# Reordering the prologue and the ScalarE and VectorE queues of a fused perceiver layer

## The chip, the cores and the metric

One core of a Trainium2 chip runs the whole kernel in one launch. The metric is the device time in microseconds (us); lower is better. The engines have short names in the profile: PE is TensorE's matmul, PEld its weight load, DVE is VectorE, ACT is ScalarE, POOL is GpSimd, SP is SyncE, which here only issues DMAs and waits for semaphores.

## The reference

A layer of three residual steps on `x` of shape (2, 128, 256), in float32:

```
x = x + xattn(layernorm(x), ctx)    # 16 heads, 8 key heads of 128, 2 x 2048 keys of width 128
x = x + attn(layernorm(x))          # causal, 16 heads in 4 groups, 128 keys
x = x + ffn(layernorm(x))           # shared expert and 16 experts of width 128, top 2
```

The change touches only the first step. In it `q = x @ Wq`, `k = ctx @ Wk`, `v = ctx @ Wv`, `softmax(q k / sqrt(128) + mask) v` and the projection by `Wo`.

## The kernel before

**Work.** The keys are never projected. For each key head `g` of eight (a "group" below) the kernel computes `q` for both batch rows and the two query heads (`q_project`, L581), turns `Wk` (`wk_transpose`, L575) and folds it into `q` (`q_fold`, L593), so that the scores are products of the folded `q` with the transposed context `ctxT`. Every float32 operand is split in a rounded "hi" part, made by ACT, and a "lo" rest, made by DVE or POOL; each product is three matmuls (`product`, L551: hi by lo, lo by hi, hi by hi).

**Prologue.** SP loads `x`, the first `Wq` and `Wk`, and the context in eight chunks of 256 KB (`load_ctx`, L291), with the mask of 256 KB for each batch half between them. DVE and POOL do the first layernorm. PE turns each context chunk by four 128x128 transposes (`ctx_chunk`, L558); ACT copies the hi part out (L979), DVE makes the lo part (L1312). `busy` (L673) issues matmuls on a tile of ones whose result nobody reads.

**A group.** Eight beats on PE (`beat`, L644), each with one `score` (L599: six matmuls of 512 columns, a half row of scores for one batch and one head). DVE adds the mask and takes the minimum (`mask_pair`, L1349), and when both halves of a row are there ACT takes the exponential (`exp_row`, L1043). DVE turns two rows of probabilities in 32x32 blocks (`turn`, L1371), SP's DMAs move the blocks to their places (`move_blocks`, L312), ACT rounds them (`p_round`, L1049), POOL makes the rest (`rest_p`, L432), and PE multiplies them with the context in the next group (`attend`, L614). The sum `oT` goes through `Wv` (`y_project`) and `Wo` (`out_project`, L634), with ACT's `yT_copy` (L1065) and DVE's `yT_rest` (L1386) between these two, and DVE adds the result to `x` (`add_out`, L1389). There are two of these units in a group, one for each batch half; "odd" below is the unit of the second half, which is finished in the group after, "even" that of the first half.

**Order.** Nothing is planned at run time: the order on each engine is the order of the program, and a wait for a semaphore holds everything behind it on that engine. For a middle group the two orders that matter are

```
DVE before: mask 0, fold_rest(g,1), add_out(even), denominators, oT_rest(odd), mask 1, mask 2,
            yT_rest(odd), q_rest, wkT_rest, mask 3, turn 0, turn 1, mask 4, oT_rest(even),
            add_out(odd), denominators, mask 5, fold_rest(g+1,0), mask 6, yT_rest(even), mask 7, turn 2, turn 3
ACT before: ... exp_row 0, yT_copy(odd), q_copy, wkT_copy, p_round(0,3), wq_round, exp_row 1, o_round,
            p_round(1,0), p_round(1,1), oT_copy, p_round(1,2), fold_copy, yT_copy(even), exp_row 2,
            p_round(1,3), exp_row 3
```

PE does `q_project` and `wk_transpose` for the next group behind score 1, `out_project(odd)` behind score 3, `q_fold` behind score 5 and `out_project(even)` behind score 7. `wk_transpose(g+1)` waits for `fold_rest(g,1)`, since both use one PSUM bank.

Of the kernel before, what the change touches and what calls it, by code (L numbers as in the profile page):

```python
# [13 lines left out]
P = 128  # L14
# [16 lines left out]
def perceiver_layer(nc, x, ctx_tokens, key_mask, xq_w, xk_w, xv_w, xo_w, sq_w, skv_w, sd_w,  # L31
                    gate_w, expert_bias, sh_gate_w, sh_up_w, sh_down_w, ex_gu_w, ex_down_w, out):
    B, T, H = x.shape
    _, KEYS, VIS = ctx_tokens.shape
# [6 lines left out]
    CH = 512  # L41
# [37 lines left out]
    with ExitStack() as stack:  # L79
# [188 lines left out]
        def _(sp):  # L268
# [30 lines left out]
            load_ctx(0)  # L299
            load_ctx(1)  # L300
            load_mask(0)
            for c in range(2, B * NCH):
                load_ctx(c)
# [92 lines left out]
        def _(pool):  # L396
# [65 lines left out]

            pool.wait_ge(xn_ready, B)
# [86 lines left out]
        def _(pe):  # L550
# [122 lines left out]
            def busy(count):  # L673

                for _ in range(count):
                    pe.matmul(Q_BANK[:, 0:P], ones[:, 0:P], ones[:, 0:P], start=True, stop=True)

            pe.matmul(Q_BANK[:], ones[:, 0:P], ones[:], start=True, stop=True)
            busy(3)
            xn_transpose(0, 0, X_BANK[0])  # L680
            busy(1)
            xn_transpose(1, 0, X_BANK[1])
            wk_transpose(0)
            ctx_chunk(0)
# [3 lines left out]
            ctx_chunk(1)  # L688
# [4 lines left out]
            for m in range(BEATS):  # L693
# [10 lines left out]
                if m == 7:  # L704
                    q_fold(1)
# [270 lines left out]
        def _(act):  # L976
            act.preload_act_table(ACT.Exp)

# [93 lines left out]
            def group(g, wq_on, fold_on, out_on, last=False):  # L1072
# [8 lines left out]
                if out_on:  # L1081
                    yT_copy(2 * (g - 2) + 1)
# [3 lines left out]
                p_round(g - 1, 0, 3)  # L1086
                if wq_on:
                    wq_round(g + 2)
# [8 lines left out]
                yT_copy(2 * (g - 1))  # L1097
                exp_row(g, 2)
                p_round(g - 1, 1, 3)
                if not last:  # L1100
                    exp_row(g, 3)
# [6 lines left out]
            wq_round(0)  # L1108
            for b in range(B):
                xnT_copy(b, 0, X_BANK[b])  # L1110
            wkT_copy(0)
            ctx_chunk(0)
            ctx_round(0)
            q_copy(0)
            ctx_chunk(1)
            ctx_chunk(2)
            fold_copy(0, 0)
            ctx_chunk(3)
# [171 lines left out]
        def _(dve):  # L1290
# [108 lines left out]
            def group(g, fold_on, out_on, last=False):  # L1399

                mask_pair(g, 0)
                fold_rest(g, 1)
                if out_on:
                    add_out(2 * (g - 2), 2 * (g - 2), 0)
                denominators(2 * (g - 1), 0)
                if out_on:
                    oT_rest(2 * (g - 2) + 1, O_BANK[1], 1)
                mask_pair(g, 1)
                mask_pair(g, 2)
                if out_on:  # L1410
                    yT_rest(2 * (g - 2) + 1)
                if fold_on:
                    q_rest(g + 1)
                    wkT_rest(g + 1)
                mask_pair(g, 3)
# [69 lines left out]
            for b in range(B):  # L1485
                xnT_rest(b, 0, X_BANK[b])
            wkT_rest(0)
            ctx_chunk(0)
            q_rest(0)
            ctx_chunk(1)  # L1490
            ctx_chunk(2)
            fold_rest(0, 0)
            ctx_chunk(3)
# [257 lines left out]
```

## Time and profile before

| what | value |
|---|---|
| time, median of 3 runs (lowest to highest) | 354.51 us (353.88 to 354.74) |
| time of the profiled execution | 353.88 us |
| its span, first to last instruction | 352.1 us |
| PE, PEld busy | 93%, 84% |
| DVE, ACT, POOL busy | 79%, 66%, 70% |
| cross attention with its prologue | about 0 to 240 us |

The profile gives busy time as a share of the span and shows the span in 40 slices; PE is at nine tenths or more in nearly every slice from the eighth on. The trace behind it has the start and the length of every instruction, the idle time of its engine just before it, and what ended that idle time.

### The profile page before, as it was taken

What the parts mean: (1) busy time and instruction counts of PE and PEld (TensorE: products, weight loads), DVE (VectorE), ACT (ScalarE), POOL (GpSimd) and SP (SyncE); (2) the same over time, 40 slices, a digit from 0 to 9 for tenths busy, and PEclk for the clock granted to TensorE, in tenths of its full rate; (3) what the DMA queues carried; (4) which work ended last, traced back from release to release, by engine and by line L of the source; (5) the groups of instructions that cost most, each with busy time, mean ns of one, the idle gap of its engine ahead of it and who ended that gap; (6) DMA issues with size and microseconds to landing.
All of it is one profiled execution on the core that took longest, in us unless ns stands there. A gap on an engine that the chain in (4) does not pass through costs nothing.

```text
span 352.1 us, 6886 instructions
## 1 busy us (share of the span) xinstructions
PE 329.0 (93%) x2231; PEld 297.1 (84%) x2231; DVE 278.7 (79%) x472; ACT 231.5 (66%) x410; POOL 244.9 (70%) x150
## 2 busy tenths in 40 slices
PE   6875699999999999999999999998989999888996
PEld 4664599999999999999999988997878897588995
DVE  4599877988988989889889889735568844579997
ACT  4487577687677777777767687973246675257762
POOL 4839499599599599599598499778154868434550
PEclk9999989999999999999999999999999999999999
DMA  7705886886895895895795796693034040403630
GB/s 199 243 25 132 203 194 150 204 198 140 205 205 129 206 206 126 207 207 126 179 203 118 169 218 171 161 314 94 8 89 151 0 149 4 149 14 90 189 112 31
DMA packets 33332, 52.07 MB, mean 148 GB/s; under 512 B 5792, under 2 KB 23328, under 8 KB 33312
## 3 DMA queue, kind: packets, MB, share of 16 engines
q1 hardware_dynamic: 33312, 51.82, 58.9%
q8 instruction: 10, 0.16, 0.2%
q14 instruction: 10, 0.08, 0.1%
HBM read 20.08 MB, written 0.26 MB: 58 GB/s over the span
## 4 chain that ended last, share of the span: by engine, by line
PE 69%; DVE 8%; POOL 7%; issue 5%; ACT 4%; SPq 3%; DMA 3%; DVEq 0%; POOLq 0%; ACTq 0%
PE bank L554 11%; PE bank L555 11%; PE bank L556 10%; PE pair L554 10%; PE pair L556 10%; PE pair L555 10%; POOL pT L417 3%; POOL ctx_lo L417 3%; SPq L262 3%; DMA ctx_raw<-in_ctx_dram 2%; POOL ctxT_lo L417 2%; PE bank L801 1%; PE pair L793 1%; PE bank L832 1%; DVE resid L1680 1%
## 5 line engine op out<-in xcount | busy, mean ns | idle before, releaser
L417 POOL TENSOR_TENSOR pT<-pT,pT_hi 128x1024 fp32r<-128x1024 f32 x60 | 143.0, 2409 | 38.7 <-ACT pT_hi L1056 38.5
L1046 ACT ACTIVATE probs<-probs,lowest 128x2048 f32<-128x2048 f32 x32 | 64.2, 2007 | 23.6 <-DVE lowest L1366 23.5
L1056 ACT ACTIVATE pT_hi<-pT 128x1024 fp32r<-128x1024 f32 x60 | 61.6, 1052 | 16.2 <-DMA pT<-blocks 14.1
L555 PE MATMUL bank<-pT,ctx_hi 128*128 128x256 f32 x240 | 69.0, 288 | 0.0
L554 PE MATMUL bank<-pT_hi,ctx_lo 128*128 128x256 f32 x240 | 68.7, 286 | 0.0
L556 PE MATMUL bank<-pT_hi,ctx_hi 128*128 128x256 f32 x240 | 68.4, 285 | 0.0
L554 PE MATMUL pair<-ctxT_hi,qk_lo 128*128 128x512 f32 x128 | 51.7, 404 | 5.7 <-DVE qk_lo L1322 2.5
L1366 DVE CUSTOM_DVE_ANT_0 probs<-pair,mask_bias,lowest 128x1024 f32<-128x1024 f32 x32 | 41.0, 1281 | 12.7 <-PE pair L556 11.8
L556 PE MATMUL pair<-ctxT_hi,qk_hi 128*128 128x512 f32 x128 | 50.4, 394 | 0.0
L555 PE MATMUL pair<-ctxT_lo,qk_hi 128*128 128x512 f32 x128 | 50.3, 393 | 0.0
L554 PEld LDWEIGHTS bank<-pT_hi,ctx_lo 128*128 128x128 f32 x240 | 45.7, 191 | 1.5 <-POOL pT L417 0.5
L555 PEld LDWEIGHTS bank<-pT,ctx_hi 128*128 128x128 f32 x240 | 45.6, 190 | 1.0
L556 PEld LDWEIGHTS bank<-pT_hi,ctx_hi 128*128 128x128 f32 x240 | 46.1, 192 | 0.0
L417 POOL TENSOR_TENSOR ctx_lo<-ctx_raw,ctx_hi 128x512 fp32r<-128x512 f32 (+1 forms) x19 | 31.2, 1651 | 21.0 <-ACT ctx_hi L1258 18.8
L1366 DVE CUSTOM_DVE_ANT_0 probs<-pair,mask_bias 128x1024 f32<-128x1024 f32 x32 | 38.5, 1204 | 6.9 <-PE pair L556 6.9
L1377 DVE STREAM_TRANSPOSE blocks<-probs 128x2048 f32<-128x2048 f32 x16 | 36.4, 2306 | 0.0
L1377 DVE STREAM_TRANSPOSE ctx_raw<-probs 128x2048 f32<-128x2048 f32 x14 | 31.9, 2306 | 1.2 <-POOL ctx_lo L417 1.2
L554 PEld LDWEIGHTS pair<-ctxT_hi,qk_lo 128*128 128x128 f32 x128 | 24.2, 189 | 10.3 <-DVE ctxT_lo L1316 2.7
L556 PEld LDWEIGHTS pair<-ctxT_hi,qk_hi 128*128 128x128 f32 x128 | 24.2, 189 | 5.5
L417 POOL TENSOR_TENSOR ctxT_lo<-blocks,ctxT_hi 128x1024 fp32r<-128x1024 f32 (+1 forms) x12 | 22.0, 1843 | 8.8 <-DVE ctxT_hi L1462 8.3
L555 PEld LDWEIGHTS pair<-ctxT_lo,qk_hi 128*128 128x128 f32 x128 | 24.3, 190 | 3.1
L1396 DVE SCALAR_TENSOR_TENSOR resid<-bank,rden,resid 128x256 f32<-128x256 f32 x32 | 15.4, 481 | 7.0 <-PE bank L556 6.5
(236 smaller groups left out, 810.8 us busy)
## 6 DMA issues: line engine op xcount, KB each, us to landing
pT<-blocks SPq DMA_DIRECT2D x128, 128.0 KB, 2.3
pT<-ctx_raw SPq DMA_DIRECT2D x112, 128.0 KB, 2.3
ctx_raw<-ffn_experts_gate_up_dram SPq DMA_DIRECT2D x16, 256.0 KB, 2.9
wq<-in_L_xattn_Wq_dram SPq DMA_DIRECT2D x8, 256.0 KB, 2.6
ctx_raw<-in_ctx_dram SPq DMA_DIRECT2D x8, 256.0 KB, 6.5
wo<-in_L_xattn_Wo_dram SPq DMA_DIRECT2D x8, 256.0 KB, 3.0
blocks<-in_L_attn_w_q_dram SPq DMA_DIRECT2D x4, 512.0 KB, 4.0
blocks<-in_L_attn_w_dense_dram SPq DMA_DIRECT2D x4, 512.0 KB, 4.4
```

Of the source, the lines that this page charges most:

```text
L262: eng.dma_start(pT[p][LN * q:LN * (q + 1), a].bitcast(F32), blocks[p][LN * a:LN * (a + 1), q]).then_inc(landed[p], 16)
L417: pool.tensor_tensor(dst, src, hi.bitcast(F32), ALU.subtract).then_inc(ready, 1)
L554: pe.matmul(dst, w[1], x[0], start=start, stop=False)
L555: pe.matmul(dst, w[0], x[1], start=False, stop=False)
L556: return pe.matmul(dst, w[0], x[0], start=False, stop=stop)
L793: mm = pe.matmul(SC[b][:, h * P:(h + 1) * P], q2T[:, h, b * T:(b + 1) * T], k2T[:, b * T:(b + 1) * T], start=True, stop=True)
L801: pe.matmul(PC[b][:], v2[:, b], p2T[:, b], start=True, stop=True).then_inc(c2_psum, 1)
L1046: act.activation(probs[:, j], probs[:, j], ACT.Exp, bias=lowest[:, p, j, 1:2], scale=-1.0, accum_out=den[:, p, j:j + 1]).then_inc(exps, 1)
L1056: act.activation(hi_slot(c), chunk(p, c).bitcast(F32), ACT.Copy).then_inc(pT_hi_ready, 1)
L1366: dve.tensor_tensor_reduce(out=probs[:, j, keys], in0=pair[m % 2][:], in1=mask_bias[:, p, keys], scale=-SCALE, scalar=lowest[:, p, j, 0:1] ...
L1377: dve.transpose(blocks[p][:, :, j].rearrange("p q k t -> p k q t"), probs[:, j].rearrange("p (k q t) -> p k q t", q=QD, t=LN)).then_inc(tu ...
L1396: dve.scalar_tensor_tensor(resid[:, b, :], YO_BANK[:, j * H:(j + 1) * H], rden[:, p, j:j + 1], resid[:, b, :], ALU.mult, ALU.add).then_inc ...
```

## The change

Five edits. The first context chunk is loaded from ACT's queue, as ACT's first DMA, and the mask of the first half now stands ahead of the other chunks on SP's queue. PE's `busy` matmuls go, the context chunks 0 and 1 are turned earlier, and ACT and DVE follow in their order; POOL no longer waits for the layernorm before its first `rest_wq`. `q_fold(1)` in group 0 stands behind score 6 instead of score 7. In every later group DVE does `fold_rest(g,1)` behind `add_out` and `denominators`, and `yT_rest(odd)` behind `q_rest` and `wkT_rest`. ACT does both `yT_copy` behind the `p_round` that used to follow them, the even one behind `exp_row 2` too.

```diff
--- before.py
+++ after.py
@@ -296,10 +296,8 @@
 
             load_wq(0)
             load_wk(0)
-            load_ctx(0)
-            load_ctx(1)
             load_mask(0)
-            for c in range(2, B * NCH):
+            for c in range(1, B * NCH):
                 load_ctx(c)
             load_mask(1)
             load_o(0)
@@ -459,8 +457,6 @@
 
             power(0, 0)
             power(1, 0)
-
-            pool.wait_ge(xn_ready, B)
             rest_wq(0)
             mask(0)
             mask(1)
@@ -670,22 +666,15 @@
                     out_project(2 * (g - 1), g - 1)
 
             pe.wait_ge(consts, 7)
-            def busy(count):
-
-                for _ in range(count):
-                    pe.matmul(Q_BANK[:, 0:P], ones[:, 0:P], ones[:, 0:P], start=True, stop=True)
-
             pe.matmul(Q_BANK[:], ones[:, 0:P], ones[:], start=True, stop=True)
-            busy(3)
-            xn_transpose(0, 0, X_BANK[0])
-            busy(1)
-            xn_transpose(1, 0, X_BANK[1])
+            ctx_chunk(0)
+            for b in range(B):
+                xn_transpose(b, 0, X_BANK[b])
             wk_transpose(0)
-            ctx_chunk(0)
+            ctx_chunk(1)
             pe.wait_ge(xnT_ready, B)
             q_project(0, 0)
             q_project(0, 1)
-            ctx_chunk(1)
             ctx_chunk(2)
             ctx_chunk(3)
             q_fold(0)
@@ -701,7 +690,7 @@
                     q_project(1, 0)
                     q_project(1, 1)
                     wk_transpose(1)
-                if m == 7:
+                if m == 6:
                     q_fold(1)
             for m in range(BEATS):
                 if m == 2:
@@ -975,6 +964,7 @@
         @block.scalar
         def _(act):
             act.preload_act_table(ACT.Exp)
+            act.dma_start(ctx_raw[:, 0:CH], ctx_v[1, :, 0:CH]).then_inc(ld_ctx[0], 16)
 
             def ctx_chunk(c):
                 b, k = divmod(c, NCH)
@@ -1078,12 +1068,12 @@
                     oT_unit(2 * (g - 2) + 1, 1)
                 p_round(g - 1, 0, 2)
                 exp_row(g, 0)
-                if out_on:
-                    yT_copy(2 * (g - 2) + 1)
                 if fold_on:
                     q_copy(g + 1)
                     wkT_copy(g + 1)
                 p_round(g - 1, 0, 3)
+                if out_on:
+                    yT_copy(2 * (g - 2) + 1)
                 if wq_on:
                     wq_round(g + 2)
                 exp_row(g, 1)
@@ -1094,9 +1084,9 @@
                 p_round(g - 1, 1, 2)
                 if fold_on:
                     fold_copy(g + 1, 0)
-                yT_copy(2 * (g - 1))
                 exp_row(g, 2)
                 p_round(g - 1, 1, 3)
+                yT_copy(2 * (g - 1))
                 if not last:
                     exp_row(g, 3)
 
@@ -1106,16 +1096,16 @@
                 act.activation(turned_block(f, 0), TURN_BANK[f], ACT.Copy).then_inc(final_hi_ready, 1)
 
             wq_round(0)
+            ctx_chunk(0)
             for b in range(B):
                 xnT_copy(b, 0, X_BANK[b])
             wkT_copy(0)
-            ctx_chunk(0)
+            ctx_chunk(1)
             ctx_round(0)
             q_copy(0)
-            ctx_chunk(1)
             ctx_chunk(2)
+            ctx_chunk(3)
             fold_copy(0, 0)
-            ctx_chunk(3)
 
             fold_copy(0, 1)
             ctx_chunk(4)
@@ -1399,19 +1389,19 @@
             def group(g, fold_on, out_on, last=False):
 
                 mask_pair(g, 0)
-                fold_rest(g, 1)
                 if out_on:
                     add_out(2 * (g - 2), 2 * (g - 2), 0)
                 denominators(2 * (g - 1), 0)
+                fold_rest(g, 1)
                 if out_on:
                     oT_rest(2 * (g - 2) + 1, O_BANK[1], 1)
                 mask_pair(g, 1)
                 mask_pair(g, 2)
-                if out_on:
-                    yT_rest(2 * (g - 2) + 1)
                 if fold_on:
                     q_rest(g + 1)
                     wkT_rest(g + 1)
+                if out_on:
+                    yT_rest(2 * (g - 2) + 1)
                 mask_pair(g, 3)
                 turn(g, 0)
                 turn(g, 1)
@@ -1484,13 +1474,13 @@
             norm_apply(1, 0)
             for b in range(B):
                 xnT_rest(b, 0, X_BANK[b])
+            ctx_chunk(0)
             wkT_rest(0)
-            ctx_chunk(0)
+            ctx_chunk(1)
             q_rest(0)
-            ctx_chunk(1)
             ctx_chunk(2)
+            ctx_chunk(3)
             fold_rest(0, 0)
-            ctx_chunk(3)
 
             dve.wait_ge(mask_ready, 2)
             mask_pair(0, 0)
```

## Rows read from the trace of the kernel before

**Rows 1.** The page's first line: the span.

```profile
span 352.1 us, 6886 instructions
```

**Rows 2.** Stretches: length, busy PE, PEld, DVE, ACT, POOL, granted clock, DMA share, GB/s.

```profile
116.63:143.60 26.97, 26.97 (x180) 24.85 (x179) 23.87 (x35) 20.07 (x28) 22.01 (x12) 1.00 0.78 180
43.30:46.50 3.20, 3.20 (x13) 2.83 (x12) 1.65 (x5) 3.20 (x6) 3.20 (x2) 0.51 0.93 209
```

**Rows 3.** Timeline of DVE, middle groups (start, length, instruction, idle before).

```profile
120.50 1.19 DVE L1366 CUSTOM_DVE_ANT_0 probs<-pair,mask_bias 128x1024 f32<-128x1024 f32 x1
...
123.47 1.27 DVE L1366 CUSTOM_DVE_ANT_0 probs<-pair,mask_bias,lowest 128x1024 f32<-128x1024 f32 x1
...
127.20 0.43 DVE L1329 TENSOR_TENSOR yT_lo<-bank,yT_hi 128x256 fp32r<-128x256 f32 x1 [0.42 <-ACT yT_hi L1067]
...
128.74 1.28 DVE L1366 CUSTOM_DVE_ANT_0 probs<-pair,mask_bias,lowest 128x1024 f32<-128x1024 f32 x1 [0.17 <-PE pair L556]
...
129.95 4.56 DVE L1377 STREAM_TRANSPOSE blocks<-probs 128x2048 f32<-128x2048 f32 x2
134.43 1.19 DVE L1366 CUSTOM_DVE_ANT_0 probs<-pair,mask_bias 128x1024 f32<-128x1024 f32 x1
...
137.31 1.28 DVE L1366 CUSTOM_DVE_ANT_0 probs<-pair,mask_bias,lowest 128x1024 f32<-128x1024 f32 x1
...
141.80 1.28 DVE L1366 CUSTOM_DVE_ANT_0 probs<-pair,mask_bias,lowest 128x1024 f32<-128x1024 f32 x1 [1.38 <-PE pair L556]
...
147.50 1.19 DVE L1366 CUSTOM_DVE_ANT_0 probs<-pair,mask_bias 128x1024 f32<-128x1024 f32 x1
```

**Rows 4.** Timeline of ACT in the same group.

```profile
124.79 2.01 ACT L1046 ACTIVATE probs<-probs,lowest 128x2048 f32<-128x2048 f32 x1 [1.45 <-DVE lowest L1366]
...
126.80 0.37 ACT L1067 ACTIVATE yT_hi<-bank 128x256 fp32r<-128x256 f32 x1
127.06 0.59 ACT L1009 ACTIVATE qT_hi<-bank 128x512 fp32r<-128x512 f32 x1
...
127.70 1.07 ACT L1056 ACTIVATE pT_hi<-pT 128x1024 fp32r<-128x1024 f32 x1
128.65 0.63 ACT L1027 ACTIVATE wq_hi<-wq 128x512 fp32r<-128x512 f32 x1
...
138.82 0.39 ACT L1067 ACTIVATE yT_hi<-bank 128x256 fp32r<-128x256 f32 x1 [1.33 <-PE bank L556]
```

**Rows 5.** Timeline of PE in the same group: wk_transpose and the first matmul of out_project(even).

```profile
123.70 0.28 PE L579 MATMUL bank<-ident,wk 128*128 128x128 f32 x1
...
142.92 0.28 PE L554 MATMUL bank<-wo_hi,yT_lo 128*128 128x256 f32 x1
```

**Rows 6.** Timeline, group 7 and the stretch behind it, DVE and POOL.

```profile
208.52 0.43 DVE L1329 TENSOR_TENSOR yT_lo<-bank,yT_hi 128x256 fp32r<-128x256 f32 x1 [1.29 <-ACT yT_hi L1067]
208.86 1.27 DVE L1366 CUSTOM_DVE_ANT_0 probs<-pair,mask_bias,lowest 128x1024 f32<-128x1024 f32 x1
...
216.36 0.48 DVE L1383 SCALAR_TENSOR_TENSOR oT_lo<-bank,some_key,oT_hi 128x256 fp32r<-128x256 f32 x1 [0.61 <-ACT oT_hi L1063]
...
230.64 9.48 POOL L417 TENSOR_TENSOR pT<-pT,pT_hi 128x1024 fp32r<-128x1024 f32 x4 [4.11 <-ACT pT_hi L1056]
```

**Rows 7.** DMA issues with KB and us to landing: chunk 1 (issued 2.71), first mask (3.18).

```profile
ctx_raw<-in_ctx_dram SPq DMA_DIRECT2D x1, 256.0 KB, 5.3
blocks<-in_mask_BxS_bf_dram SPq DMA_DIRECT2D x1, 256.0 KB, 6.5
```

**Rows 8.** Timeline of the prologue: PE's q_project and q_fold, and DVE's q_rest.

```profile
7.85 0.36 PE L554 MATMUL bank<-xnT_hi,wq_lo 128*128 128x256 f32 x1 [0.45 <-DVE xnT_lo L1309]
11.50 0.47 PE L554 MATMUL bank<-qT_hi,wkT_lo 128*128 128x512 f32 x1
10.16 0.69 DVE L1329 TENSOR_TENSOR qT_lo<-bank,qT_hi 128x512 fp32r<-128x512 f32 x1 [1.41 <-ACT qT_hi L1009]
```

**Rows 9.** Timeline of PE, group 1: wk_transpose(2).

```profile
42.31 0.30 PE L579 MATMUL bank<-ident,wk 128*128 128x128 f32 x1 [2.87 <-DVE qk_lo L1322]
```

## The prediction

> **What bounds the kernel now.** I read the page first: a span of 352.1 us [rows 1], with PE busy nearly throughout. Then I cut the cross attention into groups by PE's scores and asked for the busy time of one middle group [rows 2]: 26.97 us long, PE busy for 26.97 of them. The reader is to see that PE has no gap at all there, and that every other engine has 3 to 7 us to spare. So a middle group costs PE's own work, and a change of order on DVE or ACT can't make it shorter; it can only leave it alone or make PE wait. That is the main question for the group edits, and the timelines of DVE and ACT answer it [rows 3, 4]. For the prologue I read the timeline from 0 to 20 us and the landing times of the loads [rows 7, 8].
>
> **Group edits (every group from 1 on).** They remove and add no instruction; they change what each one stands behind. I follow the ring of work that leads from one group's mask 0 to the next one's, start to start, in the new order:
> - mask 0 to mask 1: 2.97 (120.50 to 123.47 [rows 3]); the same five operations stand between, in another order.
> - mask 1 to exp_row 0: 1.32 (to 124.79), exp_row 0 to the next ACT instruction 2.01 (to 126.80), q_copy and wkT_copy 0.64 (127.06 to 127.70), p_round 0.95 (127.70 to 128.65) [rows 4]. This p_round is new in the ring.
> - yT_copy 0.37 and 0.03 until DVE starts yT_rest (126.80 + 0.37, then 127.20 [rows 3, 4]), and 0.34 from there to the next mask (208.52 to 208.86 [rows 6]). Now mask 3 waits for all this, since yT_rest stands right ahead of it: mask 0 to mask 3 is 8.63. It was 8.24 (128.74), where PE ended last.
> - mask 3 to turn 1.21, both turns 4.48, mask 4 to mask 5 2.88 [rows 3]: 8.57.
> - mask 5 to exp_row 2 again 1.32, exp_row 2.01, p_round 0.95, yT_copy, handoff and yT_rest 0.74: mask 7 can start 5.02 behind mask 5. Before, yT_copy(even) ran at 138.82, ahead of exp_row 2 [rows 4], and mask 7 waited 1.38 for PE [rows 3].
> - mask 7, turns 2 and 3, next mask 0: 5.70 (141.80 to 147.50).
>
> The sum is 8.63 + 8.57 + 5.02 + 5.70 = 27.92 us. Nothing in this ring waits for PE, and it is longer than PE's 26.97. So DVE and ACT become the bound and each group costs 0.95 more. Where PE then waits: mask 7 moves from 141.80 to at least 137.31 + 5.02 = 142.33 in the first round and later by the delay of mask 5, out_project(even) needs yT_lo, ready about 0.2 behind the start of mask 7, and it was issued at 142.92 [rows 5]; and wk_transpose, at 123.70, now needs fold_rest 2.24 behind mask 0 plus its 0.42 and about 0.1 of handoff, at 123.26, a slack of 0.44 that one late mask 0 uses up. Each of the two takes about half of the 0.95. Behind the waiting matmul is everything that PE has. PE's own stretch from wk_transpose to out_project is 19.2 against 19.6 in the ring, so PE adds nothing to it. The block moves by DMA and POOL's rests keep over 0.5 us of slack in this.
>
> How often: group 1 has no odd unit and no add_out, and there mask 7 still waits for PE; the ring runs free from mask 0 of group 2 to mask 0 of group 7, five rounds, 4.75 us. In group 7 the p_round ahead of yT_rest adds 0.6 to mask 3 (208.86), of which 0.6 were idle anyway at 216.36, where oT_rest waits for ACT behind a DMA [rows 6]; behind exp_row 2 some of the even yT_copy comes through. I take 0.25 for this tail, between 0 and 0.6, since the wait at 216.36 is the nearest row. POOL's last rests at 230.64 [rows 6], which the second step waits for, carry it on. Group edits: **+5.0**, between 4.0 (0.75 a group) and 5.8.
>
> **Prologue.** Before, q_project starts at 7.85, when xnT_lo is there, and chunk 1 is turned behind it. Now chunk 1 stands ahead of q_project, in PE's order, and so everything behind waits for its load. Chunk 1 keeps its issue slot of 2.71 (x, wq, wk and the mask are ahead of it), but the mask is ahead of it now. Its landing took 5.3 from issue where the mask was behind it, and the mask, in the place behind one chunk more, took 6.5 [rows 7]. As the same bytes are now ahead of chunk 1, I take 6.5: it lands at 9.2, at 8.0 on the one side, at 9.7 (where the mask landed) on the other. Four transposes take 0.45 (from the same trace), so q_project starts at 9.75, 1.90 late. q_rest ended at 10.85 and q_fold started at 11.50, held by chunk 3 [rows 8]; with 0.10 of handoff 0.55 of the delay is hidden: 1.35. The matmuls on ones go too (eight records of about 0.4 us), and PE is then idle for some 2 us ahead of the wait's end. After 2.87 us of idle [rows 9] the granted clock fell to 0.51 in group 1 [rows 2], the level of 1.2 GHz, and 256-column matmuls came 0.21 us apart instead of 0.12. The program's first matmuls show the same long durations. So I take q_project (12 matmuls) at that level: 12 x 0.096 = 1.15. Prologue: 1.35 + 1.15 = **+2.5**, between 0.1 (chunk 1 at 8.0, full clock) and 3.9 (9.7, and q_fold and the next scores slow too). A late x, as it shares the DMA engines with chunk 0, is hidden: xnT_lo has 1.9 us until 9.75. Whether chunk 0 waits for ACT's table load (0.72 to 2.00) is hidden likewise; POOL's dropped wait brings rest_wq forward by 0.5 at most and nobody waits for it. The earlier mask lands under PE's time and gives nothing. The delay reaches the end in full: the first scores, the masks, both exponentials, ctx_rest on POOL and the turns follow each other without slack.
>
> On the loads the Trainium skill ("DMA: Bandwidth & Descriptors", section "Issuing engines are not separate DMA queues") says that DMAs from several engines run on the same 16 DMA engines and interleave, and that a second issuer only saves issue time. By that rule the 1344 KB up to chunk 1 land no sooner than the same bytes did before, at 9.7 instead of 9.2, and the sum would be 0.5 higher.
>
> **q_fold(1) behind score 6.** It waits for wkT_rest, which follows mask 5 on DVE, and holds score 7 and mask 7 of group 0 by about 1.4; DVE was waiting for POOL's ctx_lo there, so the turns come 0.05 later, and fold_rest behind denominators adds 0.07 in group 1. But the scores of group 1 start later too, and the idle of 2.87 ahead of wk_transpose(2) [rows 9] shrinks to about 1.6. If the clock then stays up, PE saves about 1.5, of which mask 5 of group 1 gets only 0.4, because it stands behind oT_rest and a DMA. **-0.3**, between -0.4 and +0.2.
>
> **Sum.** 5.0 + 2.5 - 0.3 = 7.2. The profiled execution took 353.88 (a span of 352.1 and 1.8 around it) and goes to 361.1. It is 0.63 below the median of the runs, 354.51, so the forecast is 361.7.
>
> **Rivals.**
> - *Chunk 1 lands in time, or the clock stays up.* The group edits cost their 5.0, the prologue 0.1 to 1.3: 359.3 to 360.5. For it speaks that chunk 1 landed at 8.0 before, with the rates uneven; against it that the mask now stands ahead.
> - *The ring doesn't close:* ACT and DVE overlap more than start-to-start times say, PE stays the bound and only the prologue costs: 354.51 + 2.5 - 0.3 = 356.7. Against it: each link is a wait that the program states, and the ring is 0.95 over.
> - *Faster.* The ring doesn't close, and the load from ACT's queue fills DMA time that is empty before 1.8 us, so that chunk 3 lands up to 0.5 earlier and q_fold at 11.50 with it. With the 0.4 from the clock in group 1 the time is 353.6. It decides as soon as chunk 1 lands by 7.4, under the layernorm; for it speaks only that chunk 3 held q_fold, against it that two links must fail at once.
> - *The loads don't do what they say:* ACT's DMA is issued behind the table load and chunk 0 lands near 6.1. This holds the xn transposes by 0.9, still under the wait for chunk 1: no change of the forecast.
> - *Clock.* On the clock the Trainium skill ("TensorE: Matmul & The Clock Gate", section "What's actually happening") says that the slow level is the default and that activity lifts it. Taken as a rule for the whole prologue, q_fold and the first scores are slow as well: 363.1.
>
> **Chances.** The forecast with its own spread 0.60, the cheaper prologue 0.20, the clock 0.10, prologue alone 0.05, faster 0.05. The range from 358.2 to 363.6 leaves out the last two and the ends of the terms. A difference of under 0.3% can't be told from no change. Faster 0.04, same 0.03, slower 0.93.
>
> **What would show it.** The ring: in a middle group DVE idles ahead of yT_rest(even) with ACT's yT_hi as the releaser, mask 7 starts about 5.0 behind mask 5 and no longer waits for PE, and the group is 27.9 long with two short waits of PE, at wk_transpose and at out_project. The prologue: PE waits for the DMA of chunk 1, q_project starts near 9.75 with 0.21 us between its matmuls, the first score near 16. Group 1: the granted clock stays at 1.00. The forecast is wrong if middle groups still take 26.97, or if chunk 1 lands by 8.

## The result, and the profile after

The changed kernel takes 363.35 us (median of 4 runs, 362.82 to 363.71), the kernel before 354.62 us (4 runs, 353.88 to 354.74). The ratio is 1.0245, with a 95% interval of 1.0226 to 1.0263: 8.7 us slower, where 7.2 were forecast. The profiled execution took 363.58 us. Its span, from the first part of the page:

```profile
span 361.8 us, 6869 instructions
PE 335.4 (93%) x2223; PEld 298.9 (83%) x2223; DVE 278.7 (77%) x472; ACT 230.6 (64%) x410; POOL 244.7 (68%) x150
```

That is 9.7 us more than before [rows 1], and DVE, ACT and POOL are busy as long as before within 1 us. So the extra time is waiting. The share of PE is 93% in both kernels and doesn't show it. Two other parts of the page do. In the chain that ended last, PE's share was 69% before and is 41% now:

```profile
PE 41%; DVE 21%; issue 16%; SPq 6%; ACT 6%; POOL 5%; DMA 3%; DVEq 1%; ACTq 0%; POOLq 0%
```

The costliest groups (busy us, mean ns, then idle time ahead of them and its releaser) say where the new waits stand:

```profile
L1036 ACT ACTIVATE probs<-probs,lowest 128x2048 f32<-128x2048 f32 x32 | 64.4, 2011 | 49.7 <-DVE lowest L1356 49.7
...
L1319 DVE TENSOR_TENSOR yT_lo<-bank,yT_hi 128x256 fp32r<-128x256 f32 x16 | 6.8, 425 | 22.9 <-ACT yT_hi L1057 22.9
```

ACT's exponentials wait 49.7 us for DVE's minimum (23.5 before), and DVE's `yT_rest` waits 22.9 us for ACT's `yT_copy` (7.8 before). Two engines that wait for each other, and no resource that is full: the sign of a ring.

**Where the 9.7 us came up.** Mask 0 of a group is a good milestone, since it occurs once in each of the eight groups. Its start before and after, from DVE's timelines:

| mask 0 of group | 0 | 1 | 2 | 3 | 4 | 7 | POOL's last rests |
|---|---|---|---|---|---|---|---|
| before | 15.24 | 40.62 | 66.55 | 93.52 | 120.50 | 201.47 | 230.64 |
| after | 19.06 | 45.20 | 70.65 | 99.16 | 127.07 | 210.77 | 239.92 |
| late by | 3.82 | 4.58 | 4.10 | 5.64 | 6.57 | 9.30 | 9.28 |

The prologue gives 3.82, group 0 adds 0.76, group 1 takes 0.48 back, the five rounds from group 2 to group 7 add 5.20, the tail nothing. Another 0.4 comes up behind 240 us, where the kernel wasn't changed. From mask 0 of group 7 to the end of the span it is 150.6 before and 151.0 after, and between 150.1 and 151.4 in all fourteen profiled executions of this document, so two executions can differ there by more than 0.4. The middle group as a stretch (length, busy PE, PEld, DVE, ACT, POOL, granted clock, DMA share, GB/s), to be held against the first of [rows 2]:

```profile
99.16:127.07 27.91, 27.54 (x180) 25.08 (x179) 23.80 (x36) 19.50 (x27) 21.53 (x12) 1.00 0.75 170
```

It is 27.91 long instead of 26.97, at full clock, and now PE has gaps. The timeline of DVE in that group (start, length, instruction, idle before), beside [rows 3]:

```profile
99.16 1.19 DVE L1356 CUSTOM_DVE_ANT_0 probs<-pair,mask_bias 128x1024 f32<-128x1024 f32 x1
...
102.16 1.28 DVE L1356 CUSTOM_DVE_ANT_0 probs<-pair,mask_bias,lowest 128x1024 f32<-128x1024 f32 x1
...
107.48 0.42 DVE L1319 TENSOR_TENSOR yT_lo<-bank,yT_hi 128x256 fp32r<-128x256 f32 x1 [0.49 <-ACT yT_hi L1057]
107.82 1.28 DVE L1356 CUSTOM_DVE_ANT_0 probs<-pair,mask_bias,lowest 128x1024 f32<-128x1024 f32 x1
...
116.36 1.28 DVE L1356 CUSTOM_DVE_ANT_0 probs<-pair,mask_bias,lowest 128x1024 f32<-128x1024 f32 x1
...
121.04 0.42 DVE L1319 TENSOR_TENSOR yT_lo<-bank,yT_hi 128x256 fp32r<-128x256 f32 x1 [1.91 <-ACT yT_hi L1057]
121.38 1.28 DVE L1356 CUSTOM_DVE_ANT_0 probs<-pair,mask_bias,lowest 128x1024 f32<-128x1024 f32 x1
...
127.07 1.19 DVE L1356 CUSTOM_DVE_ANT_0 probs<-pair,mask_bias 128x1024 f32<-128x1024 f32 x1
```

Mask 0 to mask 3 is 8.66, mask 3 to mask 5 8.54, mask 5 to mask 7 5.02, mask 7 to the next mask 0 5.69. Mask 7 no longer waits for PE; the idle 1.91 stands ahead of the even `yT_rest`, with ACT as its releaser. ACT's timeline has the other half of that link, to be held against the last line of [rows 4], the even `yT_copy` at 138.82, which then ran ahead of `exp_row 2`:

```profile
117.69 2.01 ACT L1036 ACTIVATE probs<-probs,lowest 128x2048 f32<-128x2048 f32 x1 [1.93 <-DVE lowest L1356]
...
119.69 1.04 ACT L1046 ACTIVATE pT_hi<-pT 128x1024 fp32r<-128x1024 f32 x1
120.64 0.37 ACT L1057 ACTIVATE yT_hi<-bank 128x256 fp32r<-128x256 f32 x1
```

`exp_row 2` waits for mask 5, `p_round` follows, and only then comes the `yT_copy` that mask 7 stands behind. On PE the first `out_project` matmul now waits for DVE's `yT_lo`, where before it was issued at once [rows 5]. It waited 0.62 in the group before this one, and here:

```profile
121.61 0.36 PE L550 MATMUL bank<-wo_hi,yT_lo 128*128 128x256 f32 x1 [0.27 <-DVE yT_lo L1319]
```

**The prologue**, DVE from the landing of x to the transposed layernorm, beside [rows 8]:

```profile
5.62 0.43 DVE L1284 BATCH_NORM_STATS2 stats<-resid 128x6 f32<-128x256 f32 x1 [5.62 <-DMA resid<-in_x_dram]
...
7.20 0.41 DVE L1294 TENSOR_SCALAR xn<-resid,meanvar,rstd 128x256 f32<-128x256 f32 x1
7.86 1.34 DVE L1294 TENSOR_SCALAR xn<-resid,meanvar,rstd 128x256 f32<-128x256 f32 x1 [0.25 <-POOL rstd L411]
...
10.40 0.42 DVE L1299 TENSOR_TENSOR xnT_lo<-pair,xnT_hi 128x256 fp32r<-128x256 f32 x1 [0.87 <-ACT xnT_hi L984]
```

x landed at 5.62 (3.71 before), and the second `xn` took 1.34 us where the first took 0.41. PE in the same stretch:

```profile
10.88 0.58 PE L550 MATMUL bank<-xnT_hi,wq_lo 128*128 128x256 f32 x1
...
11.69 0.41 PE L550 MATMUL bank<-xnT_hi,wq_lo 128*128 128x256 f32 x1
...
15.31 0.47 PE L550 MATMUL bank<-qT_hi,wkT_lo 128*128 128x512 f32 x1 [0.61 <-DVE qT_lo L1319]
...
17.28 0.47 PE L550 MATMUL pair<-ctxT_hi,qk_lo 128*128 128x512 f32 x1 [1.03 <-DVE qk_lo L1312]
```

`q_project` starts at 10.88, 3.03 late, and its matmuls come 0.21 apart; `q_fold` is 3.81 late and so is the first score (13.46 before).

### The profile page after: what moved, and what is told of

Its sections match the earlier page's. It is cut to its first block, busy times and chain, and to the rows that moved or that the text cites. A ratio compares the mean times of both kernels' runs of the same rounds, so it can differ in the third digit from the quotient of the medians.

```text
span 361.8 us, 6869 instructions
## 1 busy us (share of the span) xinstructions
PE 335.4 (93%) x2223; PEld 298.9 (83%) x2223; DVE 278.7 (77%) x472; ACT 230.6 (64%) x410; POOL 244.7 (68%) x150
## 4 chain that ended last, share of the span: by engine, by line
PE 41%; DVE 21%; issue 16%; SPq 6%; ACT 6%; POOL 5%; DMA 3%; DVEq 1%; ACTq 0%; POOLq 0%
PE pair L550 6%; PE pair L552 6%; PE pair L551 6%; SPq L262 6%; PE bank L550 5%; PE bank L551 5%; PE bank L552 5%; DVE probs L1356 4%; DVE ctx_raw L1367 4%; POOL pT L415 3%; ACT pT_hi L1046 2%; DVE blocks L1367 2%; DVE resid L1386 2%; PE bank L790 2%; POOL ctxT_lo L415 2%
## 5 line engine op out<-in xcount | busy, mean ns | idle before, releaser
L1036 ACT ACTIVATE probs<-probs,lowest 128x2048 f32<-128x2048 f32 x32 | 64.4, 2011 | 49.7 <-DVE lowest L1356 49.7
L550 PE MATMUL pair<-ctxT_hi,qk_lo 128*128 128x512 f32 x128 | 52.9, 413 | 6.3 <-DVE lowest L1356 2.3
L1319 DVE TENSOR_TENSOR yT_lo<-bank,yT_hi 128x256 fp32r<-128x256 f32 x16 | 6.8, 425 | 22.9 <-ACT yT_hi L1057 22.9
```

What stands on the lines that cost most here:

```text
L550: pe.matmul(dst, w[1], x[0], start=start, stop=False)
L1036: act.activation(probs[:, j], probs[:, j], ACT.Exp, bias=lowest[:, p, j, 1:2], scale=-1.0, accum_out=den[:, p, j:j + 1]).then_inc(exps, 1)
L1319: dve.tensor_tensor(lo[:], src[:, 0:lo.shape[1]], hi[:].bitcast(F32), ALU.subtract).then_inc(ready, 1)
```

## Experiments

All ratios are to the kernel before, whose median in the same series was 354.12 to 354.41 us.

### The two halves apart

`g_only` is the kernel before with the group edits alone; `p_only` is the changed kernel with DVE's and ACT's group order as before.

```diff
 g_only, against before: the hunks at 1078, 1094 and 1399 of the change, nothing else
 p_only, against after: the same three hunks undone
```

> The kernel before with the four group edits alone (both yT_copy moves on ACT, fold_rest and yT_rest on DVE). Theory (a ring of DVE and ACT work of 27.9 us binds instead of PE's 26.97): middle groups 27.9 us apart, the time 5.0 to 5.8 above before, about 360. Rival (the time lost is the prologue's, which shifts everything behind it): middle groups 27.0, no difference beyond 0.5.

> The changed kernel with the four group edits undone, so prologue, queue of the first chunk and q_fold(1) alone. Theory: the first score comes near 17.3 as in the changed kernel, 3.8 late, and all of it reaches the end, since the stages behind it have no slack; with q_fold's move the time is 3.2 to 4.1 above before, about 358.3. Rival (the delay is partly absorbed in group 0 and 1): 1 to 2 above before.

`g_only`: 358.87 us, ratio 1.0146 (1.0120 to 1.0173), +4.75. `p_only`: 357.62 us, 1.0108 (1.0086 to 1.0130), +3.50. Together 8.25 of the 8.7. In `g_only` a middle group, as a stretch with the same columns as above:

```profile
95.03:122.93 27.90, 27.49 (x180) 24.98 (x179) 23.79 (x36) 20.08 (x28) 22.22 (x12) 1.00 0.76 175
```

Each of the five spacings of mask 0 from group 2 to group 7 is 27.90 or 27.91 there, so the group length belongs to the order of DVE and ACT alone, whatever the prologue did. In `p_only` the middle groups are 27.0 again, and group 1 is 24.38 long (25.93 before, 25.45 in the changed kernel), at a granted clock of 1.00 and with PE busy in all its length. So on top of the prologue edits the group edits cost 1.07 in group 1 too, a sixth round. Full clock alone isn't what makes it bind: in `g_only` the clock is 1.00 in group 1 as well, but PE waits there 1.78 for DVE and 0.87 for POOL, and the group is 25.71 long, no longer than before. The link is the even one: mask 5 to mask 7 is 5.00 there in the changed kernel, and 3.95 with a wait of 0.87 for PE in `p_only`.

### Which link of the ring

`even_only` moves only the even `yT_copy`; `odd_only` makes the rest of the group edits (the odd `yT_copy`, `yT_rest(odd)` and `fold_rest`).

```diff
 even_only, against before
                 if fold_on:
                     fold_copy(g + 1, 0)
-                yT_copy(2 * (g - 1))
                 exp_row(g, 2)
                 p_round(g - 1, 1, 3)
+                yT_copy(2 * (g - 1))
```

```diff
 odd_only, against before
                 exp_row(g, 0)
-                if out_on:
-                    yT_copy(2 * (g - 2) + 1)
...
                 p_round(g - 1, 0, 3)
+                if out_on:
+                    yT_copy(2 * (g - 2) + 1)
...
                 mask_pair(g, 0)
-                fold_rest(g, 1)
...
                 denominators(2 * (g - 1), 0)
+                fold_rest(g, 1)
...
                 mask_pair(g, 2)
-                if out_on:
-                    yT_rest(2 * (g - 2) + 1)
                 if fold_on:
                     q_rest(g + 1)
                     wkT_rest(g + 1)
+                if out_on:
+                    yT_rest(2 * (g - 2) + 1)
```

> The kernel before with one move only: on ACT yT_copy(even) behind exp_row 2 and p_round. Theory: the ring is 8.09 + 8.57 + 5.02 + 5.70 = 27.4 us, 0.4 above PE's work, so groups 27.4 apart and the time 2.0 to 2.6 above before. Rival (every added wait costs its length: mask 7 starts 0.5 late once and PE takes it up): groups 27.0 and a time within 0.5 of before.

> The kernel before with the odd moves only: yT_copy(odd) behind p_round on ACT, yT_rest(odd) and fold_rest moved on DVE. Theory: mask 5 to mask 7 is 3.0 without the even move, the ring 8.63 + 8.57 + 3.0 + 5.70 = 25.9, below PE's 26.97: groups 27.0 apart, the time within 0.5 of before. Rival (each half costs on its own, about half of the whole): 2 to 3 above before.

`even_only`: 355.73 us, 1.0058 (1.0036 to 1.0080), +1.6. `odd_only`: 354.43 us (10 runs), 1.0011 (1.0001 to 1.0020), +0.3. One group of DVE in `even_only`:

```profile
122.24 1.19 DVE L1366 CUSTOM_DVE_ANT_0 probs<-pair,mask_bias 128x1024 f32<-128x1024 f32 x1
...
143.44 0.42 DVE L1329 TENSOR_TENSOR yT_lo<-bank,yT_hi 128x256 fp32r<-128x256 f32 x1 [1.91 <-ACT yT_hi L1067]
...
149.47 1.19 DVE L1366 CUSTOM_DVE_ANT_0 probs<-pair,mask_bias 128x1024 f32<-128x1024 f32 x1
```

27.23 long, with the idle 1.91 at its place. That is less than the 27.4 expected, and so is the time, since mask 0 to mask 3 is 7.99 and not 8.09. Of `odd_only`:

```profile
121.07 1.18 DVE L1366 CUSTOM_DVE_ANT_0 probs<-pair,mask_bias 128x1024 f32<-128x1024 f32 x1
...
142.34 1.28 DVE L1366 CUSTOM_DVE_ANT_0 probs<-pair,mask_bias,lowest 128x1024 f32<-128x1024 f32 x1 [0.97 <-PE pair L556]
...
148.03 1.18 DVE L1366 CUSTOM_DVE_ANT_0 probs<-pair,mask_bias 128x1024 f32<-128x1024 f32 x1
```

26.96 long, and mask 7 waits 0.97 for PE: the longer odd link is taken from that slack. This is what a ring predicts and a sum of two costs doesn't. The odd moves alone are 0.3 us in the median and nothing per group, the even one alone is 0.25 a group, both are 0.92 a group: mask 0 to mask 3 is 7.99 in `even_only` and 8.66 with both, and those 0.67 count only when nothing later in the round waits for PE.

### Three causes in the prologue

`pool_wait` gives the changed kernel its POOL wait back. `b_no_pool_wait` takes only that wait from the kernel before.

```diff
 pool_wait, against after (b_no_pool_wait: the line taken from before)
             power(1, 0)
+            pool.wait_ge(xn_ready, B)
             rest_wq(0)
```

> The changed kernel with POOL's wait for the second xn restored ahead of its first rest_wq. Theory (that POOL subtraction slows DVE's xn beside it, 1.34 us instead of 0.41, and xn is on the path to q_project): xn takes 0.41 again, q_project starts 0.9 earlier and the time falls by 0.7 to 1.0 against the changed kernel. Rival (xn is off the path, chunk 1's load holds q_project as predicted): xn is short again, but no time is gained.

> The kernel before with POOL's wait for the second xn dropped and nothing else. Theory (DVE's xn runs beside POOL's first subtraction and is slowed from 0.41 to 1.34 us): xn 1.34, q_project 0.9 late, of which 0.55 is hidden ahead of q_fold: 0.2 to 0.6 above before. Rival (as predicted: nobody waits, POOL is only earlier): xn 0.41, within 0.2 of before.

`pool_wait`: 362.41 us, 1.0224 (1.0202 to 1.0247). That is 0.2% under the changed kernel and the intervals overlap, so the times alone don't separate them; the trace does. The second `xn` takes 0.41 again, `q_project` starts at 10.14 although x landed 0.2 later than in the changed kernel, and the first score is at 16.53 (17.28). `b_no_pool_wait`: 355.01 us (10 runs), 1.0017 (1.0002 to 1.0032), +0.7. Its POOL and DVE:

```profile
5.80 1.35 DVE L1303 TENSOR_SCALAR xn<-resid,meanvar,rstd 128x256 f32<-128x256 f32 x1 [0.25 <-POOL rstd L413]
```

```profile
5.73 1.27 POOL L417 TENSOR_TENSOR wq_lo<-wq,wq_hi 128x512 fp32r<-128x512 f32 x1
```

The same operation is 1.35 long as soon as POOL's first `wq_lo` starts 0.07 ahead of it, and it ends at 7.15, 0.15 behind POOL's end at 7.00; in the changed kernel the two ends are 9.20 and 9.05, 0.15 apart again. `ctx0_sp` and `a_busy`, which lack the wait too, show the same 1.34 and 1.35 and the same 0.15. `xnT_lo`, one of whose two inputs is in PSUM, took its usual 0.42 at 10.40 in the changed kernel, in the middle of POOL's `mask_bias` operations (9.14 to 18.70). The Trainium skill ("SBUF — State Buffer", section "SBUF: two separate sides") says that GpSimd and DVE, in a mode of two ports or with two SBUF inputs, share one port pair as a lock that is held for a whole instruction, so that the one that starts second is blocked until the other has ended. The traces agree: `xn` isn't slowed by a share, it ends when POOL lets go. The four cases alone can't show this, since POOL is 0.07 ahead in all of them, but two casts of 128x256 from SBUF to SBUF in the second step of the kernel before do. They begin 0.44 and 1.67 into a POOL operation of the same size, take 2.06 and 0.85, and both end 0.15 behind it:

```profile
264.90 2.35 POOL L417 TENSOR_TENSOR ctxT_lo<-blocks,ctxT_hi 128x1024 fp32r<-128x1024 f32 x1 [0.63 <-DVE ctxT_hi L1462]
265.34 2.06 DVE L1462 CAST ctxT_hi<-blocks 128x256 fp32r<-128x256 f32 x1
...
275.03 2.37 POOL L417 TENSOR_TENSOR ctxT_lo<-blocks,ctxT_hi 128x1024 fp32r<-128x1024 f32 x1
276.70 0.85 DVE L1462 CAST ctxT_hi<-blocks 128x256 fp32r<-128x256 f32 x1 [0.31 <-PE pair L787]
```

By that rule the dropped wait is a cost of up to one POOL operation, and the forecast had it at nothing.

`b_ctx0_act` is the kernel before with chunk 0 loaded by ACT's first DMA; `ctx0_sp` is the changed kernel with that load back on SP's queue, ahead of the mask.

```diff
 b_ctx0_act, against before
             load_wk(0)
-            load_ctx(0)
             load_ctx(1)
...
             act.preload_act_table(ACT.Exp)
+            act.dma_start(ctx_raw[:, 0:CH], ctx_v[1, :, 0:CH]).then_inc(ld_ctx[0], 16)
```

```diff
 ctx0_sp, against after
             load_wk(0)
+            load_ctx(0)
             load_mask(0)
...
             act.preload_act_table(ACT.Exp)
-            act.dma_start(ctx_raw[:, 0:CH], ctx_v[1, :, 0:CH]).then_inc(ld_ctx[0], 16)
```

> The kernel before with the first context chunk issued from ACT's queue and nothing else. Theory (x late by 1.9 through the second queue): x lands near 5.6, q_project starts near 9.7 instead of 7.85, and q_fold, which had 0.55 to spare, 1.3 late at full clock: 1.3 above before, up to 2.5 if the clock is low in q_project. Rival (a second queue only saves issue time and moves nothing): within 0.3 of before.

> The changed kernel with the first context chunk issued by SP again, behind wk and ahead of the mask; nothing else. Theory (a load in ACT's queue shares the DMA engines with x and wq and makes x land 1.9 us late): x lands near 3.7 instead of 5.6, chunk 1 lands later, near 9.5, and becomes the bound as the prediction had it: q_project near 10.1 instead of 10.9, the time 0.5 to 0.9 below the changed kernel. Rival (x is late for another reason, such as the mask's place): x still lands near 5.6.

`b_ctx0_act`: 356.29 us, 1.0060 (1.0042 to 1.0079), +1.9. `q_project` starts at 10.00 there (7.85 before) and the first score at 16.38, 2.9 late. The `busy` matmuls are all in it, but PE then idles 2.02 for the late `xn`, and `q_project`'s matmuls come 0.21 apart, at a granted clock of 0.50 from 10.0 to 12.7. So a late x brings the low clock by itself, and the four matmuls on ones of the kernel before don't prevent it. `ctx0_sp`: 364.02 us, 1.0274 (1.0253 to 1.0294), no better than the changed kernel. The loads of x, with KB and us from issue to landing, in the changed kernel, in `b_ctx0_act` and in `ctx0_sp`, the first two beside the loads of context:

```profile
resid<-in_x_dram SPq DMA_DIRECT2D x1, 256.0 KB, 4.9
ctx_raw<-in_ctx_dram ACTq DMA_DIRECT2D x1, 256.0 KB, 4.6
```

```profile
resid<-in_x_dram SPq DMA_DIRECT2D x1, 256.0 KB, 5.1
ctx_raw<-in_ctx_dram SPq DMA_DIRECT2D x7, 256.0 KB, 5.8
ctx_raw<-in_ctx_dram ACTq DMA_DIRECT2D x1, 256.0 KB, 4.9
```

```profile
resid<-in_x_dram SPq DMA_DIRECT2D x1, 256.0 KB, 2.8
```

With 256 KB in a second queue, x takes 4.9 and 5.1 us to land; without it 3.0 (in before) and 2.8. So the load of chunk 0 from ACT's queue is what makes x late. The hoped-for gain of `ctx0_sp` didn't come, though, because the edit also moved chunk 1 back. PE there:

```profile
10.07 1.12 PE L563 MATMUL pair<-ident,ctx_raw 128*128 128x128 f32 x4 [1.12 <-DMA ctx_raw<-in_ctx_dram]
10.84 0.56 PE L551 MATMUL bank<-xnT_hi,wq_lo 128*128 128x256 f32 x1
```

Chunk 1, now behind chunk 0 and the mask on one queue, lands near 10 (it landed at 8.7 in the changed kernel), and `q_project` starts at 10.84 instead of 10.88. `xnT_lo` was ready at 9.6. Taking the path of x away thus put the path of chunk 1 in its place, at nearly the same time.

`a_busy` is the changed kernel with ten 128-column matmuls on ones around chunk 0 and the xn transposes, where the kernel before had four.

```diff
 a_busy, against after
             pe.matmul(Q_BANK[:], ones[:, 0:P], ones[:], start=True, stop=True)
+            busy(4)
             ctx_chunk(0)
-            for b in range(B):
-                xn_transpose(b, 0, X_BANK[b])
+            busy(3)
+            xn_transpose(0, 0, X_BANK[0])
+            busy(3)
+            xn_transpose(1, 0, X_BANK[1])
```

> The changed kernel with matmuls on ones kept: four behind the first one, three ahead of each xn transpose. Theory (the idle PE has the low clock in q_project, 0.21 us between its matmuls): with PE busy they come 0.12 apart and the time falls by 0.9 to 1.3. Rival (matmuls on ones in front of the transposes delay the path as much as the clock gives back): within 0.3 of the changed kernel.

361.85 us, 1.0228 (1.0202 to 1.0254). `q_project` starts at 10.58 and its matmuls are 0.12 apart; the first score is at 15.74, 1.54 ahead of the changed kernel's. So the low rate of `q_project` comes from the idle PE ahead of it, and ten matmuls on ones prevent it. The profile gives the granted clock as 1.00 in this stretch of the changed kernel too (10.90 to 13.50); that it is the low clock is read from the 0.21, which is what `b_ctx0_act` has at 0.50. Mask 0 of group 1 is 2.24 ahead, that of group 7 only 1.47: group 1 is 26.81 long there (25.45), with the clock at 1.00 and PE busy for 24.31 of it. ACT's first `p_round` waits 3.13 for the moved blocks, to 43.82, where the changed kernel waits to 44.43: mask 0 comes 2.24 sooner, the blocks only 0.61. PE then waits 0.94 for POOL's rest. A third of the gain is given back, to a wait for the DMAs. The time is 1.3 us less above the kernel before than the changed kernel's is, and the two intervals overlap.

### `q_fold(1)` and the clock of group 1

`b_qfold6` is the kernel before with the move of `q_fold(1)` alone. `b_warm` is the kernel before with three matmuls on ones, of 512 columns each, ahead of `wk_transpose(2)` in group 1. `b_both` does both.

```diff
 b_qfold6, against before
-                if m == 7:
+                if m == 6:
                     q_fold(1)
```

```diff
 b_warm, against before
                     q_project(g + 1, 1)
+                    if isinstance(g, int) and g == 1:
+                        for _ in range(3):
+                            pe.matmul(YO_BANK[:], ident[:], ones[:], start=True, stop=True)
                     wk_transpose(g + 1)
```

> The kernel before with q_fold(1) behind score 6 instead of score 7 and nothing else. Theory (with the prologue edits alone mask 0 of group 2 came 24.4 us after mask 0 of group 1 instead of 25.9, since PE's clock doesn't fall in group 1, and group 0 lost 0.76 by it): 0.3 to 0.8 below before, faster than both kernels. Rival (as predicted, only 0.3, or the clock falls where it did): within 0.3 of before.

> The kernel before with three matmuls of 512 float32 columns on ones, whose result nobody reads, in PE's idle of 2.87 us ahead of wk_transpose(2) in group 1. Theory (that idle lets the clock fall to 0.51 for 3.2 us): the clock stays at 1.00 in group 1, scores 2 and 3 come 1.5 earlier, and 0.4 to 1.4 reach the end. Rival (a DMA landing and POOL hold group 1 anyway): clock up, time within 0.3 of before.

> The kernel before with both: q_fold(1) behind score 6 and the three matmuls on ones. Theory: the two gains are the same gain (the clock in group 1), so this is within 0.3 of the better of the two alone. Rival (they add): 0.5 or more below the better one.

`b_qfold6`: 354.52 us (12 runs against 29), 0.9999 (0.9986 to 1.0013): no change, where 0.3 to 0.8 less was expected. In its trace the clock, low at 43.30 to 46.50 before [rows 2], is high there and low in group 0 instead:

```profile
31.00:34.00 3.00, 3.00 (x10) 2.39 (x9) 2.15 (x6) 2.10 (x2) 3.00 (x2) 0.61 0.96 210
...
42.00:47.00 5.00, 3.79 (x22) 3.13 (x23) 3.58 (x9) 4.98 (x8) 4.49 (x2) 1.00 0.83 183
```

Group 0 is 25.83 long (25.38 before), group 1 24.79 (25.93). The changed kernel has a low stretch late in group 0 too (and a second one, at 0.50, from 42 to 44):

```profile
30.00:34.00 4.00, 1.66 (x13) 1.44 (x12) 3.96 (x5) 3.33 (x8) 3.31 (x1) 1.00 0.16 48
34.00:38.00 4.00, 4.00 (x11) 2.79 (x11) 3.16 (x7) 2.39 (x4) 4.00 (x2) 0.57 0.95 209
```

PE was busy for 1.66 of the four microseconds ahead of it, behind DVE's turns. That alone doesn't bring the clock down: PE was busy for 1.66 of the four microseconds from 26 to 30 in the kernel before too, and for 1.64 of those from 30 to 34 in `a_busy`, and both kept 1.00 behind it.

`b_warm`: 354.16 us, 0.9992 (0.9981 to 1.0002), again no change, where 0.4 to 1.4 less was expected. In its profiled execution the clock was low although nothing differs from the kernel before up to there:

```profile
30.00:34.00 4.00, 3.23 (x8) 2.55 (x9) 3.11 (x8) 2.32 (x4) 4.00 (x2) 0.57 0.74 164
```

The other executions say more. `q_fold(1)` is at its old place in seven of the profiled executions. In the kernel before and in `odd_only` the low stretch is in group 1, behind an idle PE of 2.87 and 2.91 us; in `g_only`, `even_only`, `b_warm`, `b_no_pool_wait` and `b_ctx0_act` it is between 30 and 38 us, and group 1 has 1.00. So the move of `q_fold(1)` isn't needed for a group 1 at full clock. What the low stretch costs in group 0 depends on the move: with `q_fold(1)` behind score 7 group 0 is 25.35 to 25.39 long in all seven, low or not; behind score 6 it is 25.41 (`b_both`) and 25.43 (`a_busy`) at full clock, but 25.83 in `b_qfold6` and 26.14 in the changed kernel, with low stretches in it.

`b_both`: 355.87 us, 1.0029 (1.0008 to 1.0050), and not within 0.3 of the better single edit as expected. Five of its twelve runs lie at 353.4 to 354.4 and seven at 355.8 to 357.1. The mean granted clock on record is 1.00 in each of the five and 0.986 to 0.990 in each of the seven, so the seven had a low stretch that the five hadn't. The profiled one, 353.89, is of the five; where the stretch lies in the others, and why it costs about 2.5 us there, is in no trace here and stays open. In `b_qfold6` the clock doesn't sort the runs so (353.28 at 0.995, 354.57 at 1.00). What the three kernels show is that the place of the low stretch is not fixed by the program alone, and that neither edit alone is worth anything that these runs can measure.

No experiment was faster than the kernel before.

## Why the prediction was right, and which of its steps missed

**The ring: right.** The sum of links was 27.92 and the group is 27.91; `g_only` alone costs 4.75 where the group edits were put at 5.0. The sum as a method is borne out link by link (8.63, 8.57, 5.02 and 5.70 forecast, 8.66, 8.54, 5.02 and 5.69 measured) and by `even_only` and `odd_only`, where other parts of the ring are left and the group is 27.23 and 26.96 long. PE waits at `out_project` and `wk_transpose`, as forecast, though more at the first: 0.43 between the starts of two matmuls there and 0.26 at the other, over their usual distance, in the group from 99.16. The rival in which the ring doesn't close is excluded by both.

**Rounds and tail: one miss of 1.07.** Group 1 was taken as free of the ring. That holds in `g_only`, where PE waits in it for other things; with the prologue edits PE has no wait there, and the even link binds in it as well, for 1.07 (25.45 against 24.38 in `p_only`). The first of the five rounds was 28.51, since an `oT_copy` stood behind a `p_round` that waited 0.88 for a DMA, and that added 0.6, which the first round in `g_only` (27.91) doesn't have. The tail, taken as 0.25, gave 0.0: from mask 0 of group 7 to POOL's last rests it is 29.15 against 29.17.

**The prologue: the kind of each effect was seen, the size was not.** Forecast +2.5, measured +3.8 in the first score, near the upper end of the 0.1 to 3.9 that the text gave. `q_project` was 3.03 late where 1.90 was forecast, and that is nearly all of the difference. In medians `p_only` costs 3.50 for prologue and `q_fold(1)` together, where 2.2 was forecast.
- "A late x is hidden" failed. It rested on chunk 1 landing at 9.2, and on a late x that costs its 1.91 and nothing more. Chunk 1 landed at 8.7, so with the 0.86 from landing to `q_project` that `ctx0_sp` shows its bound was near 9.6, and the x path became the one that ended last: x 1.91 late, `xn` 0.93 longer, `q_project` at 10.88. With x as late but the short `xn`, `pool_wait` has it at 10.14, so the late x alone is enough to pass the forecast 9.75. `ctx0_sp` shows that the chunk-1 bound is a real one, at 10.84, once its load stands further back.
- "Nobody waits for" POOL's earlier `rest_wq` failed as a reason. Nobody waits for its result, but DVE's `xn` waits for the port. It costs about 0.7: 0.74 at `q_project` in the traces, 0.7 in the medians of `b_no_pool_wait` (0.1 to 1.1 by its interval).
- The low clock was right in place and size: from its first matmul to the transposes behind it `q_project` takes 2.73 us, against 1.53 in `a_busy`, 1.20 more where 1.15 was forecast. Its cause was taken as the dropped matmuls on ones and the wait for chunk 1; `b_ctx0_act` shows that the late x is enough. The rival in which `q_fold` and the first scores are slow as well gave 363.1, close to the measured 363.35, but it isn't what happened: `q_fold`'s matmuls start 0.31 and 0.23 apart, against 0.32 and 0.22 before.
- The rival in which ACT's DMA stands behind the table load is out: it was issued at 0.75. What it did was worse than that rival, which had left x alone.
- With two queues the first 1344 KB were there at 8.7 us in the changed kernel and at 8.3 in `b_ctx0_act`, with one queue at 9.7 in the kernel before and at 10.0 in `ctx0_sp`; x took 4.9 us instead of 3.0. The Trainium skill ("DMA: Bandwidth & Descriptors", section "Issuing engines are not separate DMA queues") says that DMAs of several issuers run on the same 16 DMA engines and interleave, and that a second issuer saves only issue time. The late x agrees with the interleaving. The gain of 1.0 in the landing is more than the 0.47 by which chunk 1 was issued ahead of the old place of these bytes. In the forecast the rule was weighed for chunk 1, which landed sooner than it gives, and not for x, where it decided.

**`q_fold(1)`: the reason failed, the size isn't shown.** Forecast -0.3. Alone, in `b_qfold6`, the move gives nothing within 0.5 us either way, so -0.3 is neither borne out nor excluded. The clock did stay at 1.00 in group 1, as forecast, but it did so too in five executions without the move, and it fell in group 0 in its place, where the move makes it cost something. Over groups 0 and 1 the traces of `p_only` and of the kernel before differ by -0.79 (+0.76 and -1.55).

Term by term, from the traces:

| term | forecast | in the traces |
|---|---|---|
| five rounds, groups 2 to 7 | 4.75 | 5.20 |
| ring in group 1 | 0 | 1.07 |
| tail | 0.25 | 0.0 |
| prologue | 2.5 | 3.82 |
| groups 0 and 1 without the ring | -0.3 | -0.79 |
| behind 240 us | 0 | 0.42 |
| sum | 7.2 | 9.72 |

Ring and prologue both came out too low in the forecast, and the time lies near the upper end of the range that the text gave (358.2 to 363.6). In the medians the sum is 1.5 low and not 2.5. The profiles differ by 9.7 and the medians by 8.7, since the profiled execution before was 0.7 below its median and the one after 0.2 above. One reason is that the landing of the loads varies: with an unchanged prologue, mask 0 of group 0 began between 15.24 and 16.14 in seven executions, and the profiled execution before was the earliest of them. Against their mean of 15.73 the prologue costs 3.3 and not 3.8.

## What to carry to other kernels

When engines wait for each other in turn, add up start to start around the ring, with every operation that stands ahead of the awaited one, and compare the sum with the period of the engine that is full: two moves of 0.3 and 1.6 us cost 4.75 together, because slack against the full engine is used once. A dropped wait isn't free because nobody reads its result; ask what the earlier operation will run beside. And a load on a second queue can delay the most urgent one on the first: here it made x 1.9 us late.

## What the runs showed of the hardware

- A float32 `tensor_scalar` of DVE from SBUF to SBUF, 128x256, takes 0.41 us alone and 1.34 to 1.35 when a POOL `tensor_tensor` of 1.26 to 1.27 us has started 0.07 us ahead of it; it ended 0.15 us behind POOL in four kernels. A DVE cast of 128x256 from SBUF to SBUF takes 2.06 or 0.85 us, by whether it begins 0.44 or 1.67 into a POOL operation of 2.35 or 2.37; it ends 0.15 behind it either way.
- A 256 KB load on ACT's queue, issued at 0.75, moved the landing of the 256 KB of x on SP's queue from 3.0 us behind its issue to 4.9 and 5.1, while the first 1344 KB together landed 1.0 us or more sooner (8.7 and 8.3, against 9.7 and 10.0 with one queue).
- In two programs that are the same up to 42 us, the kernel before and `b_warm`, the granted clock was 1.00 in one profiled execution and 0.57 in the other between 30 and 34 us. The place of a low stretch can differ between executions of the same instructions.
- The profile's granted clock can read 1.00 where the matmuls run at the low rate: from 10.90 to 13.50 us in the changed kernel 256-column matmuls start 0.21 us apart, as they do at a granted clock of 0.50 in `b_ctx0_act`, and 0.12 apart in `a_busy`.
